# The recurrent attention block of a four-part network: unrolled over its token blocks, with its normalizing moved between engines and its value products placed among its key products

## What was changed

The loop over blocks is written out, with constant semaphore counts. The input of four blocks lies in a ring `xb` that serves the normalizing, the inner residual and the outer residual; its statistics (`mvX`) are taken by VectorE at the end of the stage before (`mid_stats`), and the scales of all blocks are made at once. The mean is left in the two residual sums (`x1`, `o3`), put right in the statistics and, for the stored result, by `shift_x3` in the last stage. `y_rms`, `h2n` and the normalized rows `xr` are written by ScalarE (Identity with scale and bias). GpSimd takes the residual sum of `o3` and the token difference `d2`. On TensorE each value product follows a key product two or three later and accumulates in its bank; `k2` is a ring of three.

```diff
+            def mid_stats(b):
+                dve.wait_ge(s_o2, b + 1)
+                p4.start(b)
+                stats(p4, o2, st2, mv2)
+                p4.end()
+                cp(mvX[:, bass.ds(b * TPB, TPB), :], mv2[:, :, :])
...
-        x_pre, x_fin = sb("x_pre", [P, TPB, D]), sb("x_fin", [P, TPB, D])
-        y_new, y_res = sb("y_new", [P, TPB, D]), sb("y_res", [P, TPB, D])
+        XS, KS = 4, 3
+        xb = [sb(f"xb{n}", [P, TPB, D]) for n in range(XS)]
...
-        k2 = [sb(f"k2_{s}", [P, HC, BLK], fp32r) for s in ("hi", "lo")]
+        k2 = [sb(f"k2_{s}", [P, KS, BLK], fp32r) for s in ("hi", "lo")]
...
         @block.gpsimd
-            def normed(b):
-                ...
-                for t in range(TPB):
-                    last = nc.gpsimd.tensor_scalar(y_new[:, t, :], x_pre[:, t, :], mvA[:, t, 0:1], rootA[:, 0, t:t + 1], SUB, MUL)
+            def residual_add(b):
+                for n in range(2):
+                    pool.wait_ge(c_f1, 2 * b + n + 1)
+                    nc.gpsimd.tensor_tensor(o3[:, 2 * n:2 * n + 2, :], o3[:, 2 * n:2 * n + 2, :],
+                                            x1[b % 2][:, 2 * n:2 * n + 2, :], ADD).then_inc(c_oadd, 1)
+            def h2_step(b):
+                pool.wait_ge(c_t2, b * DC + DC)
+                for c in range(DC):
+                    pool.wait_ge(c_h2, b * DC + c + 1)
+                    nc.gpsimd.tensor_tensor(d2[:, c, :], h2T[:, c, 1:BLK + 1], h2T[:, c, 0:BLK], SUB).then_inc(c_d2, 1)
...
-            with pool.Fori(1, NBLK - 1) as i:
-                normed(i + 1)
-                mix_r_low(i)
-                squares(i)
-                scatter(i - 1)
+            for i in range(NBLK + 2):
+                if 1 <= i <= NBLK:
+                    residual_add(i - 1)
+                if i >= 2:
+                    scatter(i - 2)
+                if i < NBLK:
+                    h2_step(i)
+                    mix_r_low(i)
+                    squares(i)
...
         @block.tensor
-            def values2(b):
-                pe.wait_ge(c_k2lo, b * HC + HC)
-                token_product(b_t, k2, w_v2, HC, c_v2p)
+            def values2(b, k):
+                if k == 0:
+                    pe.wait_ge(c_h2, b * DC + DC)
+                pe.wait_ge(c_k2lo, b * HC + k + 1)
+                for t in range(TPB):
+                    for n, (i, j) in enumerate(((0, 0), (0, 1), (1, 0))):
+                        last = mm(b_t[t // 2][:, (t % 2) * D:(t % 2 + 1) * D], k2[i][:, k % KS, t * P:(t + 1) * P], w_v2[j][:, k, :],
+                                  start=k == 0 and t % 2 == 0 and n == 0, stop=k == HC - 1 and n == 2, skip_group_check=True)
...
-                keys2(b, range(0, 5))
-                if not first:
-                    route_in(b - 1)
-                keys2(b, range(5, 6))
-                if not first:
-                    route_gate(b - 1)
-                keys2(b, range(6, HC))
-                if not first:
-                    route_rank(b - 1)
-                values2(b)
-                if more:
-                    transpose_in(b + 2)
-                if not first:
-                    pe.wait_ge(r_run, b)
-                recept2(b)
+                keys2(b, 0)
+                keys2(b, 1)
+                keys2(b, 2)
+                values2(b, 0)
+                keys2(b, 3)
+                recept2(b)
+                keys2(b, 4)
+                values2(b, 1)
+                keys2(b, 5)
+                values2(b, 2)
+                keys2(b, 6)
+                values2(b, 3)
+                if routed_before:
+                    route_in(b - 1)
+                keys2(b, 7)
+                values2(b, 4)
+                if routed_before:
+                    route_gate(b - 1)
+                if b + 2 < NBLK:
+                    transpose_in(b + 2)
+                values2(b, 5)
+                values2(b, 6)
+                if routed_before:
+                    route_rank(b - 1)
+                values2(b, 7)
...
         @block.scalar
+            def y_tiles(b, ts):
+                ...
+                    last = fn(y_rms[:, t, :], xb[b % XS][:, t, :], ACT.Identity, scale=one(r12X, b, t), bias=one(nb12X, b, t))
+            def h2_normed(b):
+                ...
+                    last = fn(h2n[:, t, :], x1[b % 2][:, t, :], ACT.Identity, scale=rootB[:, t:t + 1], bias=nbB[:, t:t + 1])
+            def xr_tiles(b, ts):
+                ...
+                    last = fn(xr[b % 2][:, t, 0:D], o3[:, t, :], ACT.Identity, scale=rootD[:, t:t + 1], bias=nbD[:, t:t + 1])
...
         @block.vector
-            def pre(b):
-                ...
-                stats(pre_s, x_pre, bnA, mvA)
-                ...
-                    last = ts(y_rms[:, t, :], x_pre[:, t, :], mvA[:, t, 0:1], r12A[:, t:t + 1], SUB, MUL)
+            def out_add(b):
+                for t in range(TPB):
+                    ...
+                    last = stt(x1[b % 2][:, t, :], xb[b % XS][:, t, :], one(rootX[:, 0, :], b, t),
+                               b_w[t // 2][:, (t % 2) * D:(t % 2 + 1) * D], MUL, ADD)
...
             def final(b):
-                for t in range(TPB):
-                    last = ts(o3[:, t, :], o3[:, t, :], mvC[:, t, 0:1], rootC[:, t:t + 1], SUB, MUL)
-                tt(o3[:, :, :], o3[:, :, :], x_fin[:, :, :], ADD).then_inc(c_done, 1)
-                ...
-                    last = ts(xr[:, t, 0:D], o3[:, t, :], mvB[:, t, 0:1], rootD[:, t:t + 1], SUB, MUL)
+            def block_done(b):
+                for t in range(TPB):
+                    last = stt(o3[:, t, :], o3[:, t, :], rootC[:, t:t + 1], xb[b % XS][:, t, :], MUL, ADD)
+                tt(tiles(shift_x3, b), mvC[:, :, 0], rootC[:, :], MUL)
...
-                h_low(i + 1)
-                gated(i - 1)
-                residual(i)
-                out_add(i)
-                x1_norm(i)
-                mixes(i)
-                final(i - 1)
-                pre(i + 2)
-                scan(i + 1, 0)
-                top2(i - 1)
-                wkv_low(i + 1, 0)
-                positions(i - 1)
-                h_carry(i + 2)
-                scan(i + 1, 1)
-                wkv_low(i + 1, 1)
+                gated(i - 1)
+                out_add(i)
+                final_stats(i - 1, here)
+                scan_products(i + 1, 0)
+                block_done(i - 1)
+                mix(i, (0, 1))
+                scan_sums(i + 1, 0)
+                mix_low(i, 0)
+                mix_low(i, 1)
+                mix(i, (2, 3))
+                h2_carry(i)
+                xr_shift(i - 1)
+                scan_quotient(i + 1, 0)
+                scan_products(i + 1, 1)
+                scan_sums(i + 1, 1)
+                wkv_low(i + 1, 0)
+                h_carry(i + 2)
+                scan_quotient(i + 1, 1)
+                h_low(i + 2)
+                top2(i - 1)
+                wkv_low(i + 1, 1)
+                ranks_in(i - 1)
+                positions(i - 1)
...
         # last stage, for every block of the result
+                    fin_s.link(tt(fs[:, :], fmv[:, :, 0], fr[:, :], MUL))
+                    fin_s.link(tt(fs[:, :], fs[:, :], shift_x3[:, bass.ds(b * TPB, TPB)], ADD))
-                        last = ts(fy[n][:, t, 0:D], fy[n][:, t, 0:D], fmv[:, t, 0:1], fr[:, t:t + 1], SUB, MUL)
+                        last = ts(fy[n][:, t, 0:D], fy[n][:, t, 0:D], fr[:, t:t + 1], fs[:, t:t + 1], MUL, SUB)
```

More of the change, by code:

```diff
@@ L70, in end, with __init__, mark, wait @@
         assert self.k == self.per, self.k
+class Count:
+    def __init__(self, eng, s):
+        self.eng, self.s, self.k = eng, s, 0
+    def mark(self, ins):
+        self.k += 1
+        ins.then_inc(self.s, 1)
+    def wait(self):
+        self.eng.wait_ge(self.s, self.k)
+    def link(self, ins):
+        self.mark(ins)
+        self.wait()
 def build(nc, x_in, vecs_in, w3s_in, wg_in, wc_in, w1_in, w2_in, h1_in, h2_in, w3_in,
@@ L850, in build @@
         c_fold, c_fhi = sem("c_weights_folded"), sem("c_folded_high")
[L851 to L855, removed]
+        c_x = [sem(f"c_x_loaded{n}") for n in range(XS)]
@@ L886, in _ @@
             sp.dma_start(wg8[:, :, :], wg8_in).then_inc(r_wg, 16)
[L887 to L909, removed]
+            for b in range(1, XS):
+                sp.dma_start(xb[b][:, :, :], mid_blocks[:, b * TPB:(b + 1) * TPB, :]).then_inc(c_x[b], 16)
+            for b in range(NBLK):
+                sp.wait_ge(c_z, b + 1)
+                sp.dma_start(x3_blocks[:, b * TPB:(b + 1) * TPB, :], o3[:, :, :]).then_inc(c_st, 16)
+                if b + XS < NBLK:
+                    sp.dma_start(xb[b % XS][:, :, :], mid_blocks[:, (b + XS) * TPB:(b + XS + 1) * TPB, :]).then_inc(c_x[b % XS], 16)
             sp.wait_ge(c_st, 16 * NBLK)
@@ new lines, in transpose_mid, with keys2 @@
+            def transpose_mid(b):
+                pe.wait_ge(c_h2n, b + 1)
+                if b >= 1:
+                    pe.wait_ge(c_f1, b * 2)
```

(175 more changed lines are left out.)

522 lines of the change are left out of this document (235 added, 287 removed).

## The computation

```python
def _L1_attn_ref(x, ln1_w, ln2_w, time_decay, time_first, time_mix_k, ...):
    h = rmsnorm(x, ln1_w)
    sh = shift(h)
    xk = h * time_mix_k + sh * (1 - time_mix_k)
    xv = h * time_mix_v + sh * (1 - time_mix_v)
    xr = h * time_mix_r + sh * (1 - time_mix_r)
    k = xk @ W_key
    v = xv @ W_value
    r = jax.nn.sigmoid(xr @ W_recept)
    wkv = wkv_scan(k, v, -jnp.exp(time_decay), time_first)
    x = x + r * wkv @ W_out
    h = rmsnorm(x, ln2_w)
    sh = shift(h)
    xk = h * time_mix_k2 + sh * (1 - time_mix_k2)
    xr = h * time_mix_r2 + sh * (1 - time_mix_r2)
    k2 = jnp.square(jax.nn.relu(xk @ W_key2))
    r2 = jax.nn.sigmoid(xr @ W_recept2)
    return x + r2 * (k2 @ W_value2)
...
x = x + _layernorm(_L1_attn_ref(_layernorm(x, axis=-1), ...), axis=-1)
x = x + _layernorm(_L1_ffn_ref(_layernorm(x, axis=-1), ...), axis=-1)
```

## Baseline

| | us |
|---|---|
| median of three executions | 2022.15 |
| lowest, highest | 2017.0, 2028.2 |
| span of the profiled execution (its time on the device, by the profiler) | 2026.6 |
| first transpose of `h2n` in the attention stage (block 0) | 924.7 |
| first transpose of `h2n` of block 7 | 1428.4 |
| PE busy, whole span | 1609.4 (79%) |
| DVE busy, whole span | 1339.7 (66%) |
| ACT busy, whole span | 744.8 (37%) |
| POOL busy, whole span | 549.5 (27%) |

### Its profile

The page is one execution under the profiler, slowest core; times in us unless marked ns, Lnnn a source line. Parts: engine busy times, 40 slices in busy tenths (PEclk is TensorE's granted clock), DMA queues, the critical chain, the costliest instruction groups (busy, mean ns, idle before and its releaser), DMA issues. The chain is left out here.

```text
span 2026.6 us, 28217 instructions
## 1 busy us (share of the span) xinstructions
PE 1609.4 (79%) x8376; PEld 1291.3 (64%) x8377; DVE 1339.7 (66%) x3176; ACT 744.8 (37%) x1140; POOL 549.5 (27%) x475
## 2 busy tenths in 40 slices
PE   2698989899999999447877887887534999999950
PEld 1587878677777787436665775776432666666730
DVE  7665556656565664386898889888525666666647
ACT  4534443435353542134424433433311333333320
POOL 0102121303030303225245535436520111111122
PEclk7799999999999999768978988987766999999985
DMA  6101121212020202200101101101017511111136
GB/s 262 58 23 58 44 67 36 71 32 80 23 79 23 91 11 90 77 33 11 32 21 31 52 31 34 39 22 43 26 48 282 197 47 47 47 48 48 42 131 219
DMA packets 77523, 134.72 MB, mean 66 GB/s; under 512 B 7720, under 2 KB 53032, under 8 KB 75072
## 3 DMA queue, kind: packets, MB, share of 16 engines
q1 hardware_dynamic: 69984, 100.49, 15.1%
q0 software_dynamic: 6528, 17.97, 2.5%
q10 hardware_dynamic: 864, 14.16, 1.7%
HBM read 81.97 MB, written 50.61 MB: 65 GB/s over the span
## 5 line engine op out<-in xcount | busy, mean ns | idle before, releaser
L400 PE MATMUL bank<-ha_hi,h1w 128*128 128x512 f32 x512 | 200.5, 392 | 8.6 <-DVE ha_lo L688 8.6
L400 PE MATMUL bank<-hb_lo,h2w 128*128 128x512 f32 x512 | 199.4, 389 | 1.9 <-issue 1.9
L400 PE MATMUL bank<-hb_hi,h2w 128*128 128x512 f32 x512 | 199.8, 390 | 0.0
L400 PE MATMUL bank<-ha_lo,h1w 128*128 128x512 f32 x512 | 199.4, 389 | 0.0
L537 ACT ACTIVATE f<-bank,vecs 128x512 f32<-128x512 f32 x128 | 87.1, 689 | 230.7 <-PE bank L400 222.9
L1721 POOL DMA_INDIRECT expert_rows<-y,dest_i x72 | 69.1, 959 | 366.4 <-ACT y L1836 365.7
L1761 PE MATMUL bank<-m_hi,xT_hi 128*128 x288 | 165.3, 574 | 0.0
L400 PE MATMUL bank<-yt_hi,w 128*128 128x512 f32 x256 | 112.5, 440 | 42.5 <-issue 35.2
L331 POOL TENSOR_SCALAR o<-o,mv,r2a 128x256 f32<-128x256 f32 x32 | 39.7, 1251 | 391.7 <-ACT r2a L505 391.7
L400 PEld LDWEIGHTS bank<-ha_hi,h1w 128*128 128x128 f32 x512 | 96.1, 188 | 30.9 <-DVE ha_lo L688 11.1
L1762 PE MATMUL bank<-m_hi,xT_lo 128*128 x288 | 114.5, 397 | 0.0
(11 more groups left out here) (393 smaller groups left out, 4841.8 us busy)
## 6 DMA issues: line engine op xcount, KB each, us to landing
piece<-in_m_dram SPq DMA_DIRECT2D x48, 256.0 KB, 2.8
expert_w_hi<-piece_hi SPq DMA_DIRECT2D x48, 256.0 KB, 2.0
rows<-routed_rows SPq DMA_DIRECT2D x72, 130.0 KB, 2.1
m_hi<-expert_w_hi ACTq DMA_DIRECT2D x3, 3072.0 KB, 22.2
fy<-expert_rows SPq DMA_DIRECT2D x8, 1024.0 KB, 6.5
expert_w_lo<-piece_lo SPq DMA_DIRECT2D x48, 128.0 KB, 2.0
m_lo<-expert_w_lo ACTq DMA_DIRECT2D x3, 1536.0 KB, 26.2
xa<-in_x_dram SPq DMA_DIRECT2D x8, 512.0 KB, 5.2
```

The lines of the kernel that those rows point to most:

```text
L400: last = mm(dst[:, :], a, y, start=n == 0, stop=n == 2 * n_k - 1)
```

## A guess before measuring

VectorE bounds the attention stage at 72.0 us a period; after the change TensorE and its chain, at 56: 16 less over seven periods, 112 us, plus about 8 elsewhere. 2022 - 120 = 1902 us, range 1860 to 1950.

## On the chip

New time over old: 0.958, so faster.

The changed kernel takes 1939.0 us (median; 1934.6 to 1945.7), 0.958 of the time before, with a 95% interval of 0.956 to 0.961: 84 us less than the 2023.4 us that the kernel before took beside it. The prediction was 1902 us, with 1860 to 1950 us as its range.

What follows compares the result with a forecast made beforehand.

Steps and rivals of the forecast that it cites:

- VectorE sets the period, and most of what it does not work is space between small dependent instructions: Attention stage before: VectorE busy 62.6 of 72.0 us a period, most of the rest space between its dependent small instructions.
- VectorE loses 19 us and needs 44: Attention stage: the change takes 19 us a period from VectorE, leaving about 44 us, some 50 with gaps.
- The bound passes to TensorE's 50 us and the chain through it, 56 us a period: Attention stage after: TensorE's 50 us and its chain bound; with a few us of waiting, 56 us a period.
- Normalizing on ScalarE fits there and takes load off VectorE: Attention stage: VectorE sheds normalizing of xr (4.3 us) and y_rms (3.1); ScalarE, 42 us free, gets about 5.
- The sums, the difference and the statistics off VectorE are part of the relief: Attention stage: input statistics take 1.4 us off VectorE; residual sum and d2 are within an estimated 8 us more.
- The statistics cost nothing in the stage before: Stage before attention: the input statistics moved there cost nothing if TensorE bounds that stage.
- New hops between the engines could stretch the chain to 74 us (the way to end slower): Attention stage: hops between VectorE, ScalarE and GpSimd give 74 us a period, about 2036 us; slower by over 0.5%: 0.03.
- The last block and the start give 8 us: Attention stage's ends: last block, with values behind keys, and the shorter start give about 8 us more.
- The values follow the squares: Attention stage: values follow GpSimd's squares, 1.18 + 1.34 us for each of eight pieces, 20 us.

## Review

### Why the prediction was right in direction and range, and missed in its sum and in its main step

The main cause of the measured gain is the order in which VectorE does its work, together with less work; the order was no term of the prediction. That the time fell inside the range is in part luck: with the old order put back alone, all the moved work staying moved, the kernel took 2007 us, above the range's 1950. With all of VectorE's old work in the new order the period of the attention stage was 66.4 us, where it had been 72.0, and with work taken off VectorE as well it was 61.5. The period, in us, in four kernels that all have the written-out loop, the ring, the added buffers and the value products among the keys:

| VectorE's work | old order | new order |
|---|---|---|
| old work in full | 74.9 | 66.4 |
| new work (normalizing on ScalarE, sums and differences on GpSimd, steps fused) | 69.8 | 61.5 |

Beside the new order of TensorE, the order is worth 8.5 and 8.3 us a period, the work 5.1 and 4.9. Each of these periods is that of one execution. In whole times (medians, as a share of the time before) the order is worth 0.028 and 0.033, the work 0.013 and 0.018: with the old order and the old work put back the kernel took 1.004 of the time before, with the old order alone 0.991, with the old work alone 0.976, and as changed 0.958.

The old order costs more in this table than in the kernel before, which had 72.0 us with TensorE's old order. With order and work both put back VectorE waited 8.2 us a period for TensorE's expert logits and ranks, for which it did not wait before: the new order of TensorE makes them later. Against the kernel before, the old work in the new order gains 5.6 us a period, of which 4.3 are less idle time of VectorE and 1.3 less busy time, and the relief of VectorE 4.9 more; the relief beside the old order gains 2.2.

Point by point:

- *VectorE sets the period, and most of what it does not work is space between small dependent instructions.* The first half was right, the second was the step that failed. Of 9.4 us idle a period, 6.4 were waits for ScalarE: 2.5 for `rw_hi` and 0.9 for `xk_hi` (the high parts of two products' operands), 2.2 for `h2T` (the transposed input of the second half) and 0.9 for three roots. They arise where VectorE sends something to ScalarE and the next instruction in its queue needs the answer. The new order puts other work there: products of the scan and the finish of the block before stand between the inner normalizing and the mix, sums of the scan between the mix and its low part. In the kernel with all old work in the new order these waits came to 3.1 us a period, and VectorE was busy for 61.3 of 66.4 us, where before it was 62.6 of 72.0. In the changed kernel VectorE still idles for 10.0 of 61.5 us, 7.1 of them in waits for ScalarE: there the order did not make the idle time smaller, it kept it from growing to the 20 us or so a period that VectorE idled with the old order put back alone.
- *VectorE loses 19 us and needs 44.* Mis-sized: it lost 11.1 us a period, from 62.6 to 51.5. The instructions left had been counted at their old durations, but the scan's steps now run beside GpSimd's squares. The seven groups that slow down cost VectorE 7.2 us a period against the run in which GpSimd squared only 64 of 512 columns; in that run VectorE was busy for 42.3 us, so without this delay the 44 would about have held. Of the removed 19 us, part had been the same delay: the normalizing of `xr` took 1140 ns a tile there and `y_rms` 833, where `h2n`, which did not run beside the squares, took 382. The Trainium skill, "SBUF — State Buffer", section "Who interferes with whom", says that a VectorE instruction with two SBUF inputs contends with a GpSimd instruction that reads SBUF, and that one with at most one, outside the two-port modes, does not. The trace agrees: the product of two SBUF tensors took 1236 ns beside the squares and 692 without them, that with a PSUM operand 1222 and 1221. `xr` and `y_rms` have one tensor operand and were slow as well; whether they ran in such a mode no run shows.
- *The bound passes to TensorE's 50 us and the chain through it, 56 us a period.* The 50 us were TensorE's work at full clock, and the amount was right (53.1 x 0.94 is 50), but the full clock was not granted: it was busy for 53.1 us at 0.94, 3.1 more than forecast. The waits were too small as well, 6 us by the forecast (56 less 50): 8.4 us a period were left, 2.5 for the choice of experts (VectorE), 1.8 for the copied transposes and 0.9 for the keys (ScalarE), 1.6 for the low parts of the squares (GpSimd) and 1.5 for the mix (VectorE). The period came to 61.5 us, 5.5 more than forecast; over seven periods that is 38 us, and the forecast was 37 us too low.
- *Normalizing on ScalarE fits there and takes load off VectorE.* Right: with it back on VectorE the period was 65.4 us, 3.9 more, and the kernel 0.970 of the time before instead of 0.958.
- *The sums, the difference and the statistics off VectorE are part of the relief.* They carried no gain that shows: with normalizing, the sum of the residual, the token difference and the statistics on VectorE the period was 64.9 us, where it was 65.4 us with normalizing alone there.
- *The statistics cost nothing in the stage before.* Nothing was seen of a cost; the attention stage reached its first transposes of `h2n` 5.6 us earlier.
- *New hops between the engines could stretch the chain to 74 us (the way to end slower).* They did not in the new order. With the old order put back alone VectorE waited 6.0 us a period for GpSimd's sum and difference, and the period was 69.8 us.
- *The last block and the start give 8 us.* They gave 9.4.
- *The values follow the squares.* They do, and it is worth nothing: with the values behind the keys again (and the low parts of two weights left out to make room) the changed kernel took 0.956 of the time before, and on the kernel before the new placing took 0.999.

The Trainium skill, "Perfetto Trace Analysis", section "Identifying the Most-Contended Engine", says to find the engine with the highest occupancy and to optimize it first. This case agrees in the choice of the engine, VectorE with 62.6 of 72.0 us, but taking work off it beside the old order shortened the period by 2.2 us, where the new order with the old work gave 5.6.

What stays open is which single move in VectorE's order brings how much; only the whole order was put back. It also had to be put back with two moves on the other engines, the transposes of the input to the end of TensorE's period and the gates' exponential ahead of the hidden input on ScalarE. Open too is what VectorE's order is worth without the rest: the later place of the routing in TensorE's queue, the ring and the added buffers were in all four kernels of the table, and none of them was put back or tried alone.

### What to carry to other kernels

For an engine that sets a period, list its own waits before counting what can be taken from it: time that it waits for an answer can be filled by reordering independent work, here worth about as much as taking work away. When work is removed from a stretch that two engines share, count what remains at the duration that it will have beside its new neighbour. Where the last waits are spread over three engines, as here (2.5, 1.8, 1.6, 1.5 and 0.9 us), a single bound at full clock plus "a few us" understates the period.

### What the runs showed of the hardware that was not expected

- A small instruction of VectorE can take about as long as a whole instruction of GpSimd. With the variance chain put back into the period beside GpSimd's squares (all of VectorE's old work in the new order), a 128x4 product took 1121 ns, where other steps of that size took 160 to 190.

```profile
L1416 DVE TENSOR_TENSOR varA<-mvA,varA 128x4 f32<-128x4 f32 x5 | 5.6, 1121 | 0.2
```

- A carry of two columns took 1035 ns in the loop and was first put down to its address from a register. Written out, with a constant address, it took 1133 ns, both times beside GpSimd's low part of the mix. With the old work in the new order the same product started just ahead of that GpSimd instruction, and took 163 ns.
- GpSimd is slowed down too: its low part of a square took 1342 ns in the mean before and 1490 after, where VectorE's scan runs beside it.
